# A mask moved from TensorE's accumulation to a GpSimd multiplication for one of two head groups, with a new order of the streams

## The chip, the cores and the metric

The kernel runs on one core of a Trainium2 chip. The metric is the device time of one execution in microseconds, here the median of the timed runs. A core has five engines that work through one instruction list each and wait for each other by semaphores: TensorE (PE in the profile), VectorE (DVE), ScalarE (ACT), GpSimd (POOL) and SyncE (SP), which here only issues DMAs. Products land in PSUM, of which this kernel uses eight banks of 128 x 512 float32.

## The reference

`x` holds 16 batches of 512 nodes with 256 features, `adj` is one 512 x 512 matrix of 0 and 1 (about 3% ones) for all. Four graph layers follow each other, each with a residual sum and a layer norm:

```python
x = _layernorm(x + _L0_gnn_ref(x, adj, ...))   # graph attention, one head of 128
x = _layernorm(x + _L1_gnn_ref(x, adj, ...))   # attention of 8 heads of 32, masked by adj
x = _layernorm(x + _L2_gnn_ref(x, adj, ...))   # linear, sum over neighbours
x = _layernorm(x + _L3_gnn_ref(x, adj, ...))   # graph attention, 4 heads of 256 and an output head, then a feed-forward block
```

The change touches the second layer alone:

```python
scores = jnp.einsum('bhqd,bhkd->bhqk', q, k) * scale
scores = jnp.where((adj == 0)[None, None, :, :], -jnp.inf, scores)
attn = jax.nn.softmax(scores, axis=-1)
out = jnp.einsum('bhqk,bhkd->bhqd', attn, v)
```

## The kernel before

The 512 nodes are four tiles of 128 (`t`), the eight heads of layer 2 are two groups of four (`g`, `hh`). Each batch passes through six streams: `pre` (start of layer 1), `mid` (rest of layer 1, layers 2 and 3), `second` (queries, keys and row maxima of head group 1), `back` and `att` (layer 4) and `tail` (last norms). `AHEAD` says by how many batches a stream is ahead of the others, so in one step `mid` works on batch i+1 while `back` and `att` work on batch i.

Each stream is a list of phases (lines 189 to 210), for example `st 1 0 0` (scores of group 1, tile 0). The string `TURNS` at line 23 merges the streams: "b3" takes the next three phases of `back`. The merged order, 148 phases, is the same for every engine and every step: each engine's generator emits its part of a phase at the phase's turn. So it sets TensorE's list and the lists of VectorE, ScalarE and GpSimd as well. The banks of PSUM are handed out along the same order (lines 260 to 267): a phase gets the bank that has rested longest.

Layer 2 computes its scores twice. First, `max_scores` gives raw scores with the query on the partitions, VectorE adds the mask `edge_bias` and takes each row's maximum (`row_maxima`, line 1072); `max_to_rows` spreads the maxima to a row. Then `scores` (line 645) computes them transposed, with the key on the partitions: for each tile of four heads 12 products (line 656), four that subtract the maximum (line 660), four that add the mask as identity times `edge_bias_t` (line 663). ScalarE takes the exponential (`exps1`, line 865) into `exp_a`, which has eight slots, so two tiles of four heads. `weigh` (line 666) multiplies them with the values and with ones, for the sum (phase `pv`); it waits for each head's exponential. Behind the last tile of a group, `weighted` on VectorE (phase `on`) divides by the sum in `o_t`.

Layer 4 works on each of its heads h in this way. `spread_g` (`g3`) and `spread_f` (`fb`) lay row terms into PSUM, VectorE's `mask_rows` between them takes a masked maximum and six small steps down to `low_f_lo`. In the phases `ab h j` ScalarE takes two exponentials (lines 835 and 839), VectorE their maximum (`larger`, line 1065), and GpSimd's `cut` (line 469) multiplies this by `edge_t`, the 0 or 1 as int32, on the bits of the float. TensorE's `attend` (line 579, phase `a3 h t`) waits at t=0 for all four cuts. An `elu` follows: reciprocal of the sum on VectorE (line 1221), exponential on ScalarE (`elu_exp`, line 923), two VectorE instructions (lines 1213 and 1216). Then come the transposition `ht h k` and, behind head 3, four products `val t` (line 784). `wh` computes a head's values. `x1`, `x2`, `x3` transpose the normalised rows into `xt` or `xu` and `q 0` computes queries and keys of group 0. `h0` and `g0` belong to `pre`, `w` (line 713) is layer 2's output product, `f` and `e` are the feed-forward products.

Of the kernel before, what the change touches and what calls it, by code (L numbers as in the profile page):

```python
# [9 lines left out]
I32 = mybir.dt.int32  # L10
ALU = mybir.AluOpType
# [7 lines left out]


AT_ONCE = {"mx": 2, "st": 4}
STREAMS = {"p": "pre", "m": "mid", "s": "second", "b": "back", "a": "att", "t": "tail"}
TURNS = ("b2 t m3 t b m b m t b2 m t b3 m4 b4 m b a2 m b m b a m b a m b2 s b a2 b m b s m a s2 a2 s m s2 a s b2 a b a s b m b3 "
         "m b m2 a2 m2 s b m a b m a b m a2 b2 m2 a2 m2 a m a m a m a2 m4 a2 m a b p2 m2 b2 m b2 m b p m a4 m2 p a m a p a2 p a "
         "p a p")


AHEAD = {"pre": 2, "mid": 1, "second": 1, "back": 0, "att": 0, "tail": -1}
# [26 lines left out]
def after(b, event):  # L55

    sem, n, step = event
    return sem, b * n + step
# [20 lines left out]
def gat_mix_program(nc, x, x_t, adj, adj_t, w0, a0, wq_t, bq, wk_t, bk, wv_t, bv, wo_t, bo, w2_t, b2, wh, ah, wout,  # L79
# [13 lines left out]
    with ExitStack() as ctx:  # L93
# [179 lines left out]
        def bank(key):  # L273
            return banks[place[key]]
# [61 lines left out]
        def exp1(g, t, hh):  # L336
            return exp_a[:, (t * HG + hh) % E1, :]
# [99 lines left out]
        def _(pool):  # L437
# [42 lines left out]
            def mid_stream(b):  # L480
                yield "stats0"
                root(b, 0)
                yield "x1"
                add_row(b, "bo", xa, xa, 1)
                yield "stats1"
                root(b, 1)
                yield "x2"
                for count in highest(b, *[product_of(("x", 2, k)) for k in range(KF)]):
                    pool.wait_ge(*count)
                for j in range(2):  # L490
                    pool.tensor_tensor(two(scaled_b2, j), row2("b2"),
                                       degree[:, 2 * j:2 * j + 2].unsqueeze(2).to_broadcast([P, 2, F]), ALU.mult)\
                        .then_inc(sig.raised("degree_b2", j), 1)
                for j in range(2):
                    pool.wait_ge(*after(b, sig.value("degree_b2", j)))
                    pool.tensor_tensor(two(xa, j), two(xa, j), two(scaled_b2, j), ALU.add).then_inc(sig.raised("with_b2", j), 1)
                yield "stats2"
                root(b, 2)
# [25 lines left out]
        def _(pe):  # L524
# [112 lines left out]
            def mid_stream(b):  # L637
# [7 lines left out]
                def scores(g, t, p):  # L645
                    heads = heads_of("st", p)
                    if t == 0 and p == 0:
                        pe.wait_ge(*after(b, moved(("mr", g))))
                    for hh in heads:
                        for count in highest(b, *free(b, ("st", g, t, hh))):  # L650
                            pe.wait_ge(*count)
                    products = [("k_hi", "q_hi"), ("k_hi", "q_lo"), ("k_lo", "q_hi")]
                    for i, (k_part, q_part) in enumerate(products):
                        for hh in heads:
                            at = slice(hh * D1, (hh + 1) * D1)
                            pe.matmul(bank(("st", g, t, hh))[:], qk_of[g][k_part][at, t * P:(t + 1) * P],  # L656
                                      qk_of[g][q_part][at, :], start=i == 0, stop=False)
                    for hh in heads:
                        at, key = slice(hh * D1, (hh + 1) * D1), ("st", g, t, hh)
                        pe.matmul(bank(key)[:], first_row_r[at, :], max_rows[at, g, :], start=False, stop=False)  # L660
                    for hh in heads:
                        key = ("st", g, t, hh)
                        pe.matmul(bank(key)[:], ident_b[:], edge_bias_t[:, t, :], start=False, stop=True)\  # L663
                          .then_inc(filled(key), 1)

                def weigh(g, t):
                    if t == 0:
                        for count in highest(b, *free(b, ("o", g)), *free(b, ("sum", g)), moved("v0"), moved("v1")):
                            pe.wait_ge(*count)
                    for hh in range(HG):  # L670
                        at, h = slice(hh * D1, (hh + 1) * D1), g * HG + hh
                        pe.wait_ge(*after(b, moved(("st", g, t, hh))))
                        last = pe.matmul(bank(("o", g))[at, :], vals_a[:, t, h * D1:(h + 1) * D1], exp1(g, t, hh),  # L673
                                         start=t == 0, stop=t == T - 1)
                    if t == T - 1:
                        last.then_inc(filled(("o", g)), 1)
                    for hh in range(HG):
                        at = slice(hh * D1, (hh + 1) * D1)
                        last = pe.matmul(bank(("sum", g))[at, :], ones[:], exp1(g, t, hh), start=t == 0, stop=t == T - 1)  # L679
                    if t < T - 1:  # L680
                        last.then_inc(sig.raised("weighed", (g, t)), 1)
                    else:
                        last.then_inc(filled(("sum", g)), 1)
# [618 lines left out]
```

## Time and profile before

| | |
|---|---|
| median of 3 runs | 3149.41 us (3148.51 to 3150.68) |
| the profiled execution | 3155.41 us |
| its span, first to last instruction | 3153.6 us |
| mean granted TensorE clock | 0.956 of full |
| PE busy | 2690.0 us, 17574 matmuls |
| DVE busy | 2045.1 us |
| ACT busy | 1227.8 us |
| POOL busy | 804.2 us, 640 instructions |
| DMA | 36.74 MB, mean 12 GB/s |

Busy time is what an engine's instructions took, overlaps counted once. Idle time ahead of an instruction is listed with the engine and line that ended it. A float32 matmul appears in the trace as two records, and a few matmul records are missing. The step shown below runs from 1335.6 to 1520.0 us after the span's start.

### The profile page before, as it was taken

To read this page: it belongs to the slowest core of one execution; us is meant where nothing else is said; L and a number is where in the kernel's file an instruction comes from. 1 tells how busy PE (TensorE), PEld (TensorE's weight loads), DVE (VectorE), ACT (ScalarE), POOL (GpSimd) and SP (SyncE) were. 2 spreads that over 40 slices of the span, in tenths; PEclk is the share of its full clock that TensorE was granted. 3 is DMA by queue.
4 is the path that set the end of the run, shared out by engine and by line. 5 is a ranking of instruction groups with operands and counts; after the bars stand their busy time and mean duration, and the time that the engine had idled before them with its cause. 6 is when DMAs were issued, how large, how long until landed. Compare 5 with 4: busy or idle time off the path is not lost.

```text
span 3153.6 us, 47634 instructions
## 1 busy us (share of the span) xinstructions
PE 2690.0 (85%) x17574; PEld 2017.7 (64%) x17668; DVE 2045.1 (65%) x5503; ACT 1227.8 (39%) x2273; POOL 804.2 (26%) x640
## 2 busy tenths in 40 slices
PE   0679989898898989889898988989899898989876
PEld 0447676766666676666667666666766666676664
DVE  3547585775858577584857758485675847567473
ACT  0224334353433435344343534435254343524341
POOL 0112231322313132231313222131322223132231
PEclk9889999999999999999999999999999998999997
DMA  3000000000000000000000000000000000000000
GB/s 122 7 14 1 15 7 1 21 1 14 8 11 11 1 21 1 14 8 8 14 1 20 2 14 8 8 14 1 14 8 14 8 8 14 1 7 8 1 8 7
DMA packets 29763, 36.74 MB, mean 12 GB/s; under 512 B 2272, under 2 KB 23648, under 8 KB 29536
## 3 DMA queue, kind: packets, MB, share of 16 engines
q1 hardware_dynamic: 29536, 33.69, 3.4%
q8 instruction: 145, 2.38, 0.3%
q14 instruction: 82, 0.67, 0.1%
HBM read 25.30 MB, written 8.39 MB: 11 GB/s over the span
## 4 chain that ended last, share of the span: by engine, by line
PE 54%; DVE 24%; ACT 8%; issue 8%; POOL 4%; SPq 1%; DMA 1%; DVEq 0%; another core or an unknown queue 0%; POOLq 0%; ACTq 0%
PE bank L587 12%; PE bank L546 10%; PE bank L784 7%; PE bank L561 4%; PE bank L673 4%; PE bank L679 3%; DVE bank L1077 3%; POOL exp_b L472 3%; PE bank L540 3%; DVE picked L1044 2%; PE bank L656 2%; PE bank L713 2%; DVE exp_b L1065 2%; PE bank L663 2%; PE bank L793 2%
## 5 line engine op out<-in xcount | busy, mean ns | idle before, releaser
L472 POOL TENSOR_TENSOR exp_b<-exp_b,edge_t 128x512 int32<-128x512 int32 x320 | 437.6, 1377 | 1274.7 <-DVE exp_b L1065 1274.7
L587 PE MATMUL bank<-vals_b,exp_b 128*128 128x257 f32 x2560 | 637.1, 393 | 70.3 <-POOL exp_b L472 64.6
L587 PEld LDWEIGHTS bank<-vals_b,exp_b 128*128 128x128 f32 x2560 | 472.4, 192 | 209.7 <-POOL exp_b L472 110.7
L923 ACT ACTIVATE h_sb<-bank,rden_g_b 128x256 f32<-128x256 f32 x320 | 152.2, 475 | 664.4 <-DVE rden_g_b L1221 664.4
L1065 DVE TENSOR_TENSOR exp_b<-exp_b,low_b 128x512 f32<-128x512 f32 x320 | 261.4, 832 | 143.1 <-ACT low_b L839 142.9
L1077 DVE CUSTOM_DVE_ANT_0 bank<-bank,edge_bias 128x512 f32<-128x512 f32 x512 | 338.7, 720 | 18.4 <-PE bank L605 18.4
L871 ACT ACTIVATE exp_a<-bank 128x512 f32<-128x512 f32 x512 | 265.9, 620 | 139.1 <-remote 95.4
L818 ACT ACTIVATE vals_b<-bank 128x512 f32<-128x512 f32 (+1 forms) x192 | 103.6, 546 | 474.8 <-PE bank L784 260.5
L1044 DVE CUSTOM_DVE_ANT_0 picked<-bank,edge_bias 128x512 bf16<-128x512 f32 x384 | 242.2, 687 | 71.2 <-PE bank L561 71.2
L784 PE MATMUL bank<-wo_sb,ht_all 128*128 128x259 f32 x1024 | 233.2, 382 | 13.3 <-ACT ht_all L818 13.3
L460 POOL TENSOR_TENSOR rstd_a<-var_eps_a,neg_half 128x4 f32<-128x4 f32 x48 | 50.9, 1060 | 711.5 <-DVE var_eps_a L1021 711.5
L1213 DVE TENSOR_SCALAR h_sb<-h_sb 128x256 f32<-128x256 f32 x320 | 113.8, 356 | 173.6 <-ACT h_sb L923 173.6
L784 PEld LDWEIGHTS bank<-wo_sb,ht_all 128*128 128x128 f32 x1024 | 191.7, 190 | 45.1 <-issue 16.6
L835 ACT ACTIVATE exp_b<-bank,fg_b 128x512 f32<-128x512 f32 x256 | 180.0, 703 | 68.7 <-PE bank L561 68.7
L1221 DVE RECIPROCAL rden_g_b<-bank 128x1 f32<-128x1 f32 x320 | 52.5, 164 | 201.8 <-PE bank L587 201.4
L839 ACT ACTIVATE low_b<-bank,fg_b 128x512 f32<-128x512 f32 x256 | 181.3, 708 | 0.0
L546 PE MATMUL bank<-wh_hi,xu_hi 128*128 128x256 f32 x512 | 163.3, 319 | 4.6 <-DVE max_c L1077 4.4
L1216 DVE SCALAR_TENSOR_TENSOR h_sb<-bank,rden_g_b,h_sb 128x256 f32<-128x256 f32 x320 | 154.8, 484 | 11.3
L605 PE MATMUL bank<-qk 32*128 32x512 f32 x512 | 145.7, 497 | 18.6 <-DVE max_c L1077 16.3
L546 PE MATMUL bank<-wh_lo,xu_hi 128*128 128x256 f32 x512 | 153.6, 300 | 0.0
L546 PE MATMUL bank<-wh_hi,xu_lo 128*128 128x256 f32 x512 | 153.0, 299 | 0.0
L1121 DVE RECIPROCAL o_t<-bank 128x512 f32<-128x512 f32 x32 | 107.5, 3358 | 68.0 <-PE bank L679 68.0
(185 smaller groups left out, 5459.7 us busy)
## 6 DMA issues: line engine op xcount, KB each, us to landing
x_t<-in_x_t SPq DMA_DIRECT2D x16, 512.0 KB, 3.6
xa<-in_x SPq DMA_DIRECT2D x16, 512.0 KB, 3.8
out<-h_sb SPq DMA_DIRECT2D x16, 512.0 KB, 2.9
exp_b<-in_adj SPq DMA_DIRECT2D x1, 1024.0 KB, 7.4
edge_t<-in_adj_t SPq DMA_DIRECT2D x1, 1024.0 KB, 9.5
wo_sb<-in_L_gnn_W_out SPq DMA_DIRECT2D x1, 1024.0 KB, 12.0
ht_all<-in_L_gnn_a_heads SPq DMA_DIRECT2D x4, 256.0 KB, 9.0
exp_a<-in_L_gnn_W_heads SPq DMA_DIRECT2D x2, 512.0 KB, 4.3
```

The costliest lines, as they stand in the source:

```text
L472: pool.tensor_tensor(high_exp(idx, j).bitcast(I32), high_exp(idx, j).bitcast(I32), edge_t[:, j, :], ALU.mult)\
L546: last = pe.matmul(dst, lhs[a](k), rhs[z](k), start=k == 0 and i == 0, stop=k == ks - 1 and i == 2)
L587: last = pe.matmul(bank(key)[:, i * width:(i + 1) * width], high_exp(idx, c)[:, t * P:(t + 1) * P], vals[:, c, 0:width], start=c == 0, sto ...
L784: last = pe.matmul(bank(key)[:, 0:F + 3], ht_all[:, c, t * P:(t + 1) * P], wo3_sb[:, c, :], start=c == 0, stop=c == H3 * KF - 1)
L835: act.activation(high_exp(idx, j), bank(("top", idx))[:], ACT.Exp, bias=f_and_g(idx)[1][:, j:j + 1])\
L839: act.activation(low_exp(idx, j), bank(("low", idx))[:], ACT.Exp, bias=f_and_g(idx)[2][:, j:j + 1])\
L871: act.activation(exp1(g, t, hh), bank(key)[:], ACT.Exp, scale=SCALE1).then_inc(emptied(key), 1)
L923: act.activation(h_sb[:, t, :], bank(key)[:, 1:F + 1], ACT.Exp, scale=row["b"]["rden_g"][:, t:t + 1])\
L1044: dve.tensor_tensor_reduce(picked[:, t % 2, :], bank(key)[:], edge_bias[:, t, :], 1.0, START_MAX, ALU.add, ALU.max, r["g_max"][:, t:t + 1] ...
L1065: dve.tensor_tensor(high_exp(idx, j), high_exp(idx, j), low_exp(idx, j), ALU.max)\
L1077: dve.tensor_tensor_reduce(bank(key)[:], bank(key)[:], edge_bias[:, t, :], 1.0, START_MAX, ALU.add, ALU.max, max_c[:, g, t, hh:hh + 1]).th ...
L1216: dve.scalar_tensor_tensor(h_sb[:, t, :], bank(key)[:, 1:F + 1], row["b"]["rden_g"][:, t:t + 1], h_sb[:, t, :], ALU.mult, ALU.max).then_in ...
```

## The change

For group 1 the mask matmuls of `scores` are left out, and the product that subtracts the maximum closes the accumulation. The exponential is then taken of unmasked scores, and GpSimd multiplies each head's 128 x 512 exponentials by `edge_t`, as `cut` does. `weigh` waits for this (`cleared`) in place of the exponential. Group 0 stays as it was. `TURNS` is a new string with the same phases.

```diff
+ADDED = (0,)
-TURNS = ("b2 t m3 t b m b m t b2 m t b3 m4 b4 m b a2 m b m b a m b a m b2 s b a2 b m b s m a s2 a2 s m s2 a s b2 a b a s b m b3 "
+TURNS = ("b2 t m3 t b2 m b m b t m b t b m3 b6 m2 a3 b m2 a m2 b2 s b2 a b a m b s b a m s a s2 a2 m s2 b s b2 s a2 m b3 m3 b2 a "
...
@@ GpSimd, mid_stream
                 add_row(b, "bo", xa, xa, 1)
+                for t in range(T):
+                    yield "st", 1, t, 0
+                    for hh in range(HG):
+                        pool.wait_ge(*after(b, moved(("st", 1, t, hh))))
+                        pool.tensor_tensor(exp1(1, t, hh).bitcast(I32), exp1(1, t, hh).bitcast(I32), edge_t[:, t, :], ALU.mult)\
+                            .then_inc(sig.raised("cleared", (t, hh)), 1)
                 yield "stats1"
@@ TensorE, scores
-                        pe.matmul(bank(key)[:], first_row_r[at, :], max_rows[at, g, :], start=False, stop=False)
-                    for hh in heads:
+                        shifted = pe.matmul(bank(key)[:], first_row_r[at, :], max_rows[at, g, :], start=False,
+                                            stop=g not in ADDED)
+                        if g not in ADDED:
+                            shifted.then_inc(filled(key), 1)
+                    for hh in heads if g in ADDED else ():
                         key = ("st", g, t, hh)
                         pe.matmul(bank(key)[:], ident_b[:], edge_bias_t[:, t, :], start=False, stop=True)\
                           .then_inc(filled(key), 1)
@@ TensorE, weigh
-                        pe.wait_ge(*after(b, moved(("st", g, t, hh))))
+                        pe.wait_ge(*after(b, moved(("st", g, t, hh)) if g in ADDED else sig.value("cleared", (t, hh))))
```

GpSimd's list for one step, before. `exp_b` is a cut of layer 4, `rstd` a norm's root, `xbb` and `h_sb` are rows with a bias added:

```order
L467 TENSOR_TENSOR xbb<-xb,beta_bc 128x512 x2
L467 TENSOR_TENSOR xa<-xa,bo_bc 128x512 x2
L460 TENSOR_TENSOR rstd_b<-var_eps_b,neg_half 128x4
L472 TENSOR_TENSOR exp_b<-exp_b,edge_t 128x512 x16
L460 TENSOR_TENSOR rstd_a<-var_eps_a,neg_half 128x4
L491 TENSOR_TENSOR exp_a<-b_bc,degree 128x512 x2
L496 TENSOR_TENSOR xa<-xa,exp_a 128x512 x2
L472 TENSOR_TENSOR exp_b<-exp_b,edge_t 128x512 x4
L460 TENSOR_TENSOR rstd_a<-var_eps_a,neg_half 128x4
L472 TENSOR_TENSOR exp_a<-exp_a,edge_t 128x512
```

The same in the new kernel, whose lines stand two to eleven further down (L474 is `cut`, L491 the mask of group 1):

```order
L469 TENSOR_TENSOR xbb<-xb,beta_bc 128x512 x2
L469 TENSOR_TENSOR xa<-xa,bo_bc 128x512 x2
L462 TENSOR_TENSOR rstd_b<-var_eps_b,neg_half 128x4
L474 TENSOR_TENSOR exp_b<-exp_b,edge_t 128x512 x14
L491 TENSOR_TENSOR exp_a<-exp_a,edge_t 128x512 x4
L474 TENSOR_TENSOR exp_b<-exp_b,edge_t 128x512
L491 TENSOR_TENSOR exp_a<-exp_a,edge_t 128x512 x4
L474 TENSOR_TENSOR exp_b<-exp_b,edge_t 128x512
L491 TENSOR_TENSOR exp_a<-exp_a,edge_t 128x512 x8
L462 TENSOR_TENSOR rstd_a<-var_eps_a,neg_half 128x4
L499 TENSOR_TENSOR exp_a<-b_bc,degree 128x512 x2
```

Of the 16 cuts of heads 0 to 3, the first 14 keep their place, the 15th and 16th now stand behind four and eight masks, and eight more masks follow.

TensorE's list for group 1, before, from the scores of tile 0 on. L656, L660 and L663 are one tile of scores, L673 and L679 one weighing, L587 with four matmuls one `a3` tile:

```order
L656 MATMUL bank<-qk 128x512 x12
L660 MATMUL bank<-max_rows,first_row_r 128x512 x4
L663 MATMUL bank<-edge_bias_t,ident_b 128x512 x4
L540 MATMUL bank<-ident,h_sb 128x128 x8
L673 MATMUL bank<-exp_a,vals_a 32x512 x4
L679 MATMUL bank<-exp_a,ones 32x512 x4
L656 MATMUL bank<-qk 128x512 x12
L660 MATMUL bank<-max_rows,first_row_r 128x512 x4
L663 MATMUL bank<-edge_bias_t,ident_b 128x512 x4
L587 MATMUL bank<-vals_b,exp_b 128x257 x8
L673 MATMUL bank<-exp_a,vals_a 32x512 x4
L679 MATMUL bank<-exp_a,ones 32x512 x4
```

The same place in the new kernel (L664 and L668 are the scores, L684 and L690 the weighing, L595 is `a3`, L548 a half of the transposition):

```order
L664 MATMUL bank<-qk 128x512 x12
L668 MATMUL bank<-max_rows,first_row_r 128x512 x4
L548 MATMUL bank<-ident,h_sb 128x128 x4
L684 MATMUL bank<-exp_a,vals_a 32x512 x4
L690 MATMUL bank<-exp_a,ones 32x512 x4
L664 MATMUL bank<-qk 128x512 x12
L668 MATMUL bank<-max_rows,first_row_r 128x512 x4
L548 MATMUL bank<-ident,h_sb 128x128 x4
L595 MATMUL bank<-vals_b,exp_b 128x257 x4
L684 MATMUL bank<-exp_a,vals_a 32x512 x4
L690 MATMUL bank<-exp_a,ones 32x512 x4
L595 MATMUL bank<-vals_b,exp_b 128x257 x12
```

The mask product is gone. Between the first weighing and the next scores nothing changes, the transposition is split in two, the first `a3` tile of head 3 stands ahead of the second weighing, and three further tiles follow that weighing before the scores of the last tile.

TensorE's list around `val` and x2, before (L784 is `val`, L713 `w`, L540 with xa the transposition x2, L561 with g_r is `g34`, L629 is `h0`):

```order
L540 MATMUL bank<-ident,h_sb 128x128 x8
L784 MATMUL bank<-wo_sb,ht_all 128x259 x8
L713 MATMUL bank<-wo_sb,o_t 128x256 x8
L784 MATMUL bank<-wo_sb,ht_all 128x259 x16
L540 MATMUL bank<-ident,xa 128x128 x8
L784 MATMUL bank<-wo_sb,ht_all 128x259 x8
L561 MATMUL bank<-ident_r,g_r 128x128 x4
L629 MATMUL bank<-w_sb,x_t 128x131 x8
```

And in the new kernel (L795 `val`, L724 `w`, L548 x2, L569 `g34`, L637 `h0`):

```order
L795 MATMUL bank<-wo_sb,ht_all 128x259 x8
L637 MATMUL bank<-w_sb,x_t 128x131 x4
L724 MATMUL bank<-wo_sb,o_t 128x256 x4
L795 MATMUL bank<-wo_sb,ht_all 128x259 x8
L724 MATMUL bank<-wo_sb,o_t 128x256 x4
L795 MATMUL bank<-wo_sb,ht_all 128x259 x16
L548 MATMUL bank<-ident,xa 128x128 x8
L569 MATMUL bank<-ident_r,g_r 128x128 x4
L637 MATMUL bank<-w_sb,x_t 128x131 x4
```

The transposition x2 moved from ahead of `val` 3 to behind it, directly ahead of `g34`, and `h0` and `w` were split.

At the start of a step, the second half of `wh` of head 0 moved from behind x1 to ahead of it. On VectorE the `mask_rows` of head 0 moved from behind `stats4` to ahead of it, and of the four maxima of head 0 one instead of two stands ahead of the first row maxima. Around the end of the last row maxima, the two `wh` halves of head 3 moved behind them, one of them behind the scores of tile 3 of group 0. At the end of a step, the maximum of `ab0 0` stands ahead of the norm `norm2`, and `ab0 2` ahead of `e 0`.

## Rows read from the trace of the kernel before

**Rows 1.** The page's first part: busy us, share of the span, instructions
```profile
PE 2690.0 (85%) x17574; PEld 2017.7 (64%) x17668; DVE 2045.1 (65%) x5503; ACT 1227.8 (39%) x2273; POOL 804.2 (26%) x640
```

**Rows 2.** Busy time by stretch: us, each engine, granted clock (PEclk), DMA
```profile
1335.60:1520.00 184.40, 165.71 (x1100) 124.57 (x1105) 125.39 (x339) 76.67 (x143) 50.02 (x39) 0.97 0.03 10
1367.00:1418.00 51.00, 47.60 (x314) 34.80 (x319) 43.44 (x128) 26.31 (x50) 11.92 (x10) 1.00 0.00 1
1344.80:1354.80 10.00, 6.48 (x30) 5.79 (x30) 8.57 (x21) 1.80 (x3) 4.84 (x4) 0.67 0.00 0
1361.90:1365.10 3.20, 3.20 (x17) 3.20 (x17) 2.17 (x6) 2.66 (x5) 0.77 (x1) 0.50 0.36 123
```

**Rows 3.** Waits of PE in one step: us, times, longest
```profile
PE bank L587 <- POOL exp_b L472: 3.7, 5, 1.2
PE bank L540 <- DVE xa L1026: 3.5, 1, 3.5
PE bank L587 <- POOL exp_a L472: 2.5, 2, 1.4
...
PE bank L656 <- DVE o_t L1124: 0.2, 1, 0.2
```

**Rows 4.** Timeline, PE: start, us, line, operation; second head group
```profile
1435.55 0.97 PE L656 MATMUL bank<-qk 32*128 32x512 f32 x12 [0.15 <-DVE o_t L1124]
...
1437.55 1.90 PE L587 MATMUL bank<-vals_b,exp_b 128*128 128x257 f32 x8
1439.38 0.98 PE L656 MATMUL bank<-qk 32*128 32x512 f32 x12
...
1440.53 1.04 PE L663 MATMUL bank<-edge_bias_t,ident_b 128*128 128x512 bf16 x4
1441.40 1.04 PE L540 MATMUL bank<-ident,h_sb 128*128 128x128 f32 x8
...
1449.43 2.43 PE L587 MATMUL bank<-vals_b,exp_b 128*128 128x257 f32 x10 [1.19 <-POOL exp_b L472]
...
1461.27 1.06 PE L673 MATMUL bank<-exp_a,vals_a 128*32 128x512 f32 x8
...
1463.12 1.09 PE L540 MATMUL bank<-ident,h_sb 128*128 128x128 f32 x8
1465.04 3.75 PE L784 MATMUL bank<-wo_sb,ht_all 128*128 128x259 f32 x16 [0.83 <-ACT ht_all L818]
```

**Rows 5.** Instructions of three lines: least/median/most ns
```profile
L1213 DVE TENSOR_SCALAR h_sb<-h_sb x320: 293/294/914, 271.3 to 3127.5; 128x256 f32<-128x256 f32 x160
...
L1065 DVE TENSOR_TENSOR exp_a<-exp_a x64: 679/1372/1754, 96.6 to 2817.2; 128x512 f32<-128x512 f32 x64
...
L472 POOL TENSOR_TENSOR exp_a<-exp_a,edge_t x64: 1262/1269/1712, 97.5 to 2818.6; 128x512 int32<-128x512 int32 x64
```

**Rows 6.** Timeline, ACT: exponentials of the first tile
```profile
1437.16 2.06 ACT L871 ACTIVATE exp_a<-bank 128x512 f32<-128x512 f32 x4
```

**Rows 7.** Timeline, PE: second head group of batch 0
```profile
173.35 1.16 PE L656 MATMUL bank<-qk 32*128 32x512 f32 x12 [3.42 <-DVE o_t L1124]
...
190.58 1.04 PE L679 MATMUL bank<-exp_a,ones 128*32 128x512 f32 x8
```

**Rows 8.** Timeline, DVE and PE: start of a step
```profile
1354.13 0.69 DVE L1008 TENSOR_TENSOR xt_lo<-bank,xt_hi 128x512 fp32r<-128x512 f32 x1 [0.16 <-ACT xt_hi L823]
...
1356.66 0.69 DVE L1044 CUSTOM_DVE_ANT_0 picked<-bank,edge_bias 128x512 bf16<-128x512 f32 x1
...
1355.84 0.45 PE L546 MATMUL bank<-xt_hi,wq_hi 128*128 128x512 f32 x1
...
1360.53 0.63 PE L561 MATMUL bank<-ident_r,top_f 128*128 128x128 f32 x4 [1.74 <-DVE low_f_lo L1059]
```

**Rows 9.** Timeline, PE: `g34` behind `val` 3
```profile
1484.93 0.63 PE L561 MATMUL bank<-ident_r,g_r 128*128 128x128 f32 x4 [1.29 <-DVE g_r L1031]
```

**Rows 10.** Timeline, PE: `a0` behind the last cut of a step
```profile
1523.58 2.61 PE L587 MATMUL bank<-vals,exp_a 128*128 128x129 f32 x21 [1.41 <-POOL exp_a L472]
```

More of the change, by code:

```diff
@@ L21 @@
 AT_ONCE = {"mx": 2, "st": 4}
+ADDED = (0,)
 STREAMS = {"p": "pre", "m": "mid", "s": "second", "b": "back", "a": "att", "t": "tail"}
-TURNS = ("b2 t m3 t b m b m t b2 m t b3 m4 b4 m b a2 m b m b a m b a m b2 s b a2 b m b s m a s2 a2 s m s2 a s b2 a b a s b m b3 "
-         "m b m2 a2 m2 s b m a b m a b m a2 b2 m2 a2 m2 a m a m a m a2 m4 a2 m a b p2 m2 b2 m b2 m b p m a4 m2 p a m a p a2 p a "
-         "p a p")
+TURNS = ("b2 t m3 t b2 m b m b t m b t b m3 b6 m2 a3 b m2 a m2 b2 s b2 a b a m b s b a m s a s2 a2 m s2 b s b2 s a2 m b3 m3 b2 a "
+         "m a m s m b2 a b m a b m a m b m a2 m a3 m a m a m a p m2 a m2 a m a m b p m2 b2 m b2 m b p m a4 m p a m a p m a2 p2 a "
+         "p a")
 AHEAD = {"pre": 2, "mid": 1, "second": 1, "back": 0, "att": 0, "tail": -1}
```

## The prediction

> **What bounds the kernel now.** The profiled execution took 3155.4 us with a span of 3153.6 us, and the median of the timed runs is 3149.4 us, so the sum is made on the profiled execution and 6.0 us are taken off at the end. I read the busy times first [rows 1]: TensorE leads with 85%, GpSimd stands at 26%. TensorE's queue is one list in program order, so what counts is its work plus every wait that ends last on it. One step of the merged order lasts 184.4 us, and TensorE is busy for 165.7 us of it [rows 2]. The waits of that step add up to 18.4 us in all (13 kinds), the largest being those for the cuts of GpSimd (3.7 and 2.5), for the first normalisation (3.5), for the row terms `low_f_lo` (1.7) and for `g_r` (1.3) [rows 3, 8, 9]. Therefore a microsecond of TensorE work removed is worth a microsecond per batch, and a new wait costs as much. I then laid the timelines of the engines side by side in the stretch of the second head group, which is where the change works.
>
> **Removed: 256 mask matmuls.** A mask group of four starts at 1440.53 and the next work at 1441.40, so four masks cost 0.87 us [rows 4]. There were four such groups in a batch for the second head group, 3.5 us, and 16 batches: 56 us of TensorE's time. Nothing hides them, since the next matmul follows at once.
>
> **Added: 256 multiplications on GpSimd.** The instruction is of the form of `cut` on exp_a, 1.27 us each (least and median 1.26 and 1.27 [rows 5]). 16 in a batch are 20.3 us. GpSimd's total, 804 us, rises by 325 to 340 us to some 36% of the span, so GpSimd is not the bound over the whole. It is one in the stretch: all 16 lie between the first score product of the second group and its last weighing, which is 27.6 us long before (1435.55 to 1463.12 [rows 4]), and the cuts of head 3 are in the same queue. In the new order GpSimd has cut 1 of head 3, four masks (t=0), cut 2, four masks (t=1), cut 3, eight masks (t=2 and 3).
>
> **The stretch walked through.** Times are from the start of its first score product, which still waits for `o_t` [rows 4], so its start doesn't move against what is ahead. A tile's scores without the mask take 1.15 us (1439.38 to 1440.53), one `a3` tile 1.85 (1437.55 to 1439.38), one weighing 1.85 (1461.27 to 1463.12), a half transposition 0.5 [rows 4]. (a) ScalarE begins the exponentials of t=0 at 2.35; before at 1.6 (1437.16 [rows 6]). The new order has VectorE's maximum of head 3 ahead of the reciprocal that `elu_exp` waits for, which costs 0.7. (b) GpSimd ends cut 1 at 4.45 and begins the masks of t=0 there. Up to the end of cut 3 it then runs ten instructions: 12.7 us. VectorE puts three instructions between them, one `elu` and two maxima; where they met before, GpSimd took up to 0.45 longer (1712 ns against 1262 [rows 5]). I take 1.2 us. Cut 3 ends at 4.45 + 12.7 + 1.2 = 18.35. (c) TensorE gets to the last matmul of the first `a3` tile of head 3 well before, at about 15, because it waits already in the first weighing (masks of t=0 end at 10.4). It goes on at 18.45 and ends that tile at 18.9. (d) Then come one weighing, three `a3` tiles and the scores of t=3 with no free choice left: 1.85 + 5.55 + 1.15, to 27.45. (e) The exponential of the first head is ready 0.75 later, the four masks of t=3 run until 28.2 + 5.1 = 33.3, the last weighing ends 1.2 after that, and `val` begins at 34.5. Before, `val` begins at 1465.04 - 1435.55 = 29.5 [rows 4], its 0.83 us wait included. So this stretch costs **+5.0 us a batch with the 3.5 us gain of the masks already in it**. The waits that remain are about 4 us in the first weighing, 3.5 at `a3`, 3 at the last. Without any meeting of VectorE and GpSimd it is +3.7. With 0.6 more at each of three meetings, it is +6.5.
>
> The meetings are visible before. The `elu` instruction L1213 takes 294 ns by the median and 914 ns at most, and the maximum L1065 on exp_a takes 1372 by the median and 679 at least [rows 5]; a GpSimd instruction before takes 1.27 us, and the longest of these are longer than the shortest by 0.6 to 1.1 us, a good part of one. The Trainium skill ("SBUF — State Buffer", Who interferes with whom) says that a VectorE instruction with two SBUF inputs, or in a two-port mode, and a GpSimd instruction block each other for the whole of the one that came first. The trace agrees. By full blocking of every meeting the stretch would cost +6.5 rather than +5.0, by none +3.7; it speaks against this change.
>
> In batch 0 nothing runs beside the stretch. Before, it goes from 173.35 to 191.5 (190.58 and 0.9 behind it) [rows 7]. After, the 16 masks run one behind the other from about 175.4: 175.4 + 20.3 + 1.1 = 196.8, so +5.4. The term is 15 x 5.0 + 5.4 = **+80 us**.
>
> **Moved: the order elsewhere.** (f) Before the transpositions of x1, `wh` of the second half now runs, in the 3.5 us wait for the normalisation, and the row terms of head 0 come ahead of `stats4` on VectorE. q0 can begin when `xt_lo` is there, 1354.13 + 0.69 = 1354.9, not 1355.84; the row terms begin at 1354.8 instead of 1356.66 and `fb0` at 1358.7 instead of 1360.53 [rows 8]: -1.8. VectorE is the limit for the 50 us behind it (43.4 busy of 51, and its idle time is mostly the 0.54 us hand-over to ScalarE in each `elu` [rows 2]), and one more maximum, 0.7, now comes behind the first row maxima. I keep -1.2 a batch. The bounds are 0 (the later `wh` halves of head 3 now stand behind the last row maxima, 2 x 1.4 us of cover lost) and -4 (half of the waits for cuts and banks gone besides). (g) The transposition x2 now stands behind `val` 3 and ahead of `g34`. `g34` waited 1.29 for `g_r` [rows 9]; 0.9 of it is now covered by x2's 0.9 us. -0.9 a batch, bounds 0 and -1.3. (h) At the end of a step VectorE has two maxima ahead of `e0`, but the last cut comes at the end of a chain on GpSimd of an addition and three cuts, each 1.27 plus a maximum; it still ends at about 1523.5, where TensorE waits 1.41 [rows 10]. 0. Sum: -2.1 x 16 = **-34 us**. No DMA moves: SyncE's queue waits for the same things.
>
> Sum: 3155.4 + 80 - 34 = 3201, less 6 = **3195 us, +1.5%**.
>
> **Rivals.** **The order gives it back.** 18.4 us of waits in a step are there to be won [rows 3]. It decides if the order saves more than (15 x 5.0 + 5.4) / 16 = 5.0 us a batch outside the stretch. For it: the x1 wait and the slower clock around it (0.67 and 0.50 of full in the two windows [rows 2]) hang together, and a shorter wait may bring the full clock sooner, some 1.6 us. Against it: VectorE's queue holds back the middle. At -7 outside and +3.9 inside it gives 3149 + 64 - 112 = 3101 to 3140. **GpSimd's masks are hidden wholly**, and the masks' 56 us come out with the order's 34: 3059. It needs cut 3 to be ready by about 10 us into the stretch; ten instructions of 1.27 alone don't fit. **The waits cost more than themselves.** Three waits of 3 to 4 us stand where there was 1.2; behind the 3.5 us wait of x1 the granted clock was 0.50 for 3.2 us [rows 2], costing about 1.6 us. With +6.5 in the stretch and one such window a batch: 3149 + 103 + 16 - 25 = 3243. **The change doesn't do what it says**: the order of the built kernel shows 16 masks on GpSimd and none of group 1 on TensorE, so this has no share.
>
> **The numbers.** Forecast (3165 to 3220) 0.58; costs more 0.13; about even, which is what is between, 0.10; order gives back 0.16; masks hidden 0.03. A difference of 0.2% is about what a measurement of this kernel tells from none. Faster 0.21, same 0.08, slower 0.71. The range 3128 to 3238 leaves out the hidden case, most of the lower half of the give-back and the top of the costly one.
>
> **What would show it.** The last weighing of group 1 should wait for GpSimd's masks for some 3 us and `a3` for cut 3 of head 3 for 3 to 4, each 15 times; between the first score product of the group and the next `val`, 34 to 35 us instead of 29.5; GpSimd busy at 1130 to 1150 us; TensorE's busy time 50 to 56 us less; `g34` with under 0.5 us of wait; x1's wait shorter by 1 to 2.5 us. The forecast is wrong if cut 3 ends before 15, or if the waits outside the stretch fall from 17 to under 12 us a step.

## The result and the profile after

| | before | changed |
|---|---|---|
| median | 3150.05 us (4 runs, beside the changed kernel) | 3222.3 us (3221.9 to 3231.0, 4 runs) |
| ratio to before | | 1.0233, 95% interval 1.0213 to 1.0254 |
| span of the profiled execution | 3153.6 us | 3229.2 us |
| the stretch of group 1, mean of batches 1 to 15 | 29.5 us | 36.0 us |
| from `val` to the next batch's stretch, mean | 155.4 us | 153.7 us |

The change costs 72 us. In this table the stretch is the one of the prediction: from the start of the first score product of group 1 to the start of the first `val` product. The two last rows are read from the starts in the timelines of all batches. The profiled execution of the changed kernel, 3231.0 us, is 9 us longer than the other three, at a mean granted clock of 0.937 against 0.941 and 0.942, so its trace holds somewhat more of the slow clock than they do.

The first part of the changed kernel's page, to be held against [rows 1]:

```profile
span 3229.2 us, 47393 instructions
...
PE 2771.9 (86%) x17412; PEld 2009.3 (62%) x17412; DVE 2106.1 (65%) x5503; ACT 1223.5 (38%) x2273; POOL 1154.3 (36%) x896
```

GpSimd's busy time rose by 350 us. TensorE issues 256 matmuls fewer and its busy time still **rose** by 82 us. (The counts differ by 162 only, since the trace of before lacks the records of 94 mask matmuls. By the mask matmuls' busy time in the run with the new order, 134.0 us against 112.1, these are worth 22 us, so the true rise is nearer 60.) The extra busy time isn't work. A weighing that waits for its masks head by head is recorded as busy for nearly all of the wait: over the run, line L684 is busy for 225.3 us, where the same products of before (L673) have 136.8, and L690 for 171.7 instead of 134.6. Half clock adds to it, but isn't the main part: the run with the masks of tile 1 behind cut 3, shown below, has the same busy time (2769.5 us) at a mean clock of 0.950.

One whole step, the two parts of a stretch and a part of the next step's stretch, by window; the columns are those of [rows 2], with the granted clock third from the end:

```profile
1370.60:1560.90 190.30, 171.53 (x1089) 124.01 (x1088) 129.25 (x339) 76.27 (x143) 72.01 (x56) 0.95 0.03 9
1468.12:1485.80 17.68, 12.44 (x86) 6.33 (x86) 6.70 (x10) 11.25 (x22) 15.81 (x13) 0.99 0.01 1
1485.30:1492.10 6.80, 6.25 (x22) 2.34 (x23) 1.24 (x3) 0.47 (x1) 5.47 (x5) 0.50 0.00 0
1662.00:1672.00 10.00, 8.41 (x52) 3.12 (x54) 4.91 (x7) 6.87 (x14) 9.23 (x7) 0.83 0.00 0
```

The step is 190.3 us instead of 184.4.

TensorE's waits in that step, against [rows 3]:

```profile
PE bank L595 <- POOL exp_b L474: 6.7, 7, 2.9
PE bank L548 <- DVE xa L1037: 2.2, 1, 2.2
...
PE bank L684 <- POOL exp_a L491: 1.2, 4, 0.6
PE bank L569 <- DVE low_f_lo L1070: 1.1, 1, 1.1
```

The wait for the cuts of layer 4 grew from 3.7 to 6.7, and a new one came up, for GpSimd's masks (L684 <- L491, 1.2 us in four pieces). The wait for the first normalisation fell from 3.5 to 2.2, and of the two waits for the cuts of `exp_a`, 2.5 us together, one of 1.4 is left. All waits of the step add up to 18.9 us, hardly more than the 18.4 of before, though the step is 5.9 us longer: what the two weighings lose is in the busy time.

TensorE's timeline in the stretch, against [rows 4]. It starts at 1468.12:

```profile
1468.12 0.97 PE L664 MATMUL bank<-qk 32*128 32x512 f32 x12 [0.15 <-DVE o_t L1135]
...
1471.92 0.97 PE L664 MATMUL bank<-qk 32*128 32x512 f32 x12 [0.67 <-ACT exp_a L882]
...
1474.52 0.33 PE L548 MATMUL bank<-ident,h_sb 128*128 128x128 f32 x1 [0.92 <-DVE h_sb L1227]
...
1474.78 1.40 PE L684 MATMUL bank<-exp_a,vals_a 128*32 128x512 f32 x4
1476.80 1.05 PE L684 MATMUL bank<-exp_a,vals_a 128*32 128x512 f32 x2 [0.62 <-POOL exp_a L491]
...
1479.86 0.97 PE L664 MATMUL bank<-qk 32*128 32x512 f32 x12
...
1485.85 1.22 PE L595 MATMUL bank<-vals_b,exp_b 128*128 128x257 f32 x2 [2.90 <-POOL exp_b L474]
1487.01 1.94 PE L684 MATMUL bank<-exp_a,vals_a 128*32 128x512 f32 x8
...
1490.58 6.22 PE L595 MATMUL bank<-vals_b,exp_b 128*128 128x257 f32 x24
...
1501.12 1.13 PE L684 MATMUL bank<-exp_a,vals_a 128*32 128x512 f32 x4
...
1505.49 3.78 PE L795 MATMUL bank<-wo_sb,ht_all 128*128 128x259 f32 x16
```

GpSimd's timeline in the same stretch (L474 is a cut, L491 the masks):

```profile
1471.27 1.28 POOL L474 TENSOR_TENSOR exp_b<-exp_b,edge_t 128x512 int32<-128x512 int32 x1 [1.34 <-DVE exp_b L1076]
1472.51 5.46 POOL L491 TENSOR_TENSOR exp_a<-exp_a,edge_t 128x512 int32<-128x512 int32 x4
1477.93 1.72 POOL L474 TENSOR_TENSOR exp_b<-exp_b,edge_t 128x512 int32<-128x512 int32 x1
1479.62 4.96 POOL L491 TENSOR_TENSOR exp_a<-exp_a,edge_t 128x512 int32<-128x512 int32 x4
1484.54 1.26 POOL L474 TENSOR_TENSOR exp_b<-exp_b,edge_t 128x512 int32<-128x512 int32 x1
...
1498.63 4.97 POOL L491 TENSOR_TENSOR exp_a<-exp_a,edge_t 128x512 int32<-128x512 int32 x4 [7.86 <-ACT exp_a L882]
```

Cut 2 and cut 3 of head 3 stand behind four masks each, cut 3 ends at 1485.80, and TensorE's last matmul of the `a3` tile starts at 1485.85 after 2.90 us of nothing. Inside this wait, at 1485.3, the granted clock falls to 0.50, the lower of the engine's two levels (1.2 GHz), and stays there until 1492.1: the weighing takes 1487.01 to 1490.58, 3.57 us, where it took 1.85 before. The first weighing, which waits for the masks of tile 0, takes 1474.78 to 1479.86, 5.1 us, and the last 1501.12 to 1505.49, 4.4 us, both without slow clock. One batch later the waits for cut 3, the exponentials and the transposition are the same, but the tail runs at full clock:

```profile
1677.35 0.70 PE L595 MATMUL bank<-vals_b,exp_b 128*128 128x257 f32 x2 [2.86 <-POOL exp_b L474]
1677.98 1.06 PE L684 MATMUL bank<-exp_a,vals_a 128*32 128x512 f32 x8
...
1679.84 5.47 PE L595 MATMUL bank<-vals_b,exp_b 128*128 128x257 f32 x24
...
1694.00 0.49 PE L795 MATMUL bank<-wo_sb,ht_all 128*128 128x259 f32 x1
```

There the weighing takes 1.86 and the stretch 34.4 us. The stretches of batches 1 to 15 alternate: seven of 37.3 to 37.4 us, six of 34.4 and two of 36.0. In the 34.4 us stretch that starts at 1659.61 the slow clock (0.83 over 1662 to 1672) lies on the first weighing, which waits for GpSimd's masks in any case.

### The profile page after: what moved, and what is told of

Read it like the earlier page. It is cut to its first block, busy times and chain, and to the rows that moved or that the text cites. A ratio compares the mean times of both kernels' runs of the same rounds, so it can differ in the third digit from the quotient of the medians.

```text
span 3229.2 us, 47393 instructions
## 1 busy us (share of the span) xinstructions
PE 2771.9 (86%) x17412; PEld 2009.3 (62%) x17412; DVE 2106.1 (65%) x5503; ACT 1223.5 (38%) x2273; POOL 1154.3 (36%) x896
## 4 chain that ended last, share of the span: by engine, by line
PE 47%; DVE 24%; POOL 13%; issue 8%; ACT 6%; SPq 1%; DMA 1%; DVEq 0%; POOLq 0%; ACTq 0%
PE bank L595 10%; PE bank L554 9%; POOL exp_a L491 7%; PE bank L795 7%; POOL exp_b L474 5%; DVE bank L1088 4%; PE bank L569 3%; PE bank L684 3%; PE bank L690 3%; PE bank L548 2%; DVE picked L1055 2%; PE bank L804 2%; DVE o_t L1132 2%; ACT h_sb L934 2%; PE bank L724 2%
## 5 line engine op out<-in xcount | busy, mean ns | idle before, releaser
L474 POOL TENSOR_TENSOR exp_b<-exp_b,edge_t 128x512 int32<-128x512 int32 x320 | 461.7, 1458 | 1009.9 <-DVE exp_b L1076 1009.9
L595 PE MATMUL bank<-vals_b,exp_b 128*128 128x257 f32 x2560 | 667.7, 405 | 125.1 <-POOL exp_b L474 110.7
L595 PEld LDWEIGHTS bank<-vals_b,exp_b 128*128 128x128 f32 x2560 | 479.6, 198 | 295.6 <-POOL exp_b L474 167.2
L491 POOL TENSOR_TENSOR exp_a<-exp_a,edge_t 128x512 int32<-128x512 int32 x256 | 326.0, 1306 | 153.0 <-ACT exp_a L882 153.0
L1076 DVE TENSOR_TENSOR exp_b<-exp_b,low_b 128x512 f32<-128x512 f32 x320 | 286.2, 915 | 71.5 <-ACT low_b L850 69.6
L684 PE MATMUL bank<-exp_a,vals_a 128*32 128x512 f32 x1024 | 225.3, 655 | 26.3 <-POOL exp_a L491 13.6
L1224 DVE TENSOR_SCALAR h_sb<-h_sb 128x256 f32<-128x256 f32 x320 | 127.1, 397 | 183.5 <-ACT h_sb L934 183.5
L795 PE MATMUL bank<-wo_sb,ht_all 128*128 128x259 f32 x1024 | 233.6, 383 | 0.8 <-ACT ht_all L829 0.8
L795 PEld LDWEIGHTS bank<-wo_sb,ht_all 128*128 128x128 f32 x1024 | 192.7, 189 | 43.0 <-issue 13.6
L690 PE MATMUL bank<-exp_a,ones 128*32 128x512 f32 x1024 | 171.7, 632 | 0.0
```

The source lines that it names most:

```text
L474: pool.tensor_tensor(high_exp(idx, j).bitcast(I32), high_exp(idx, j).bitcast(I32), edge_t[:, j, :], ALU.mult)\
L491: pool.tensor_tensor(exp1(1, t, hh).bitcast(I32), exp1(1, t, hh).bitcast(I32), edge_t[:, t, :], ALU.mult)\
L595: last = pe.matmul(bank(key)[:, i * width:(i + 1) * width], high_exp(idx, c)[:, t * P:(t + 1) * P], vals[:, c, 0:width], start=c == 0, sto ...
L795: last = pe.matmul(bank(key)[:, 0:F + 3], ht_all[:, c, t * P:(t + 1) * P], wo3_sb[:, c, :], start=c == 0, stop=c == H3 * KF - 1)
L1076: dve.tensor_tensor(high_exp(idx, j), high_exp(idx, j), low_exp(idx, j), ALU.max)\
```

## The experiments

The times are medians; "before" had 3151.0 us beside the first four runs and 3150.7 beside the others.

**The old order with GpSimd's masks.** Edit, to the changed kernel:

```diff
-TURNS = ("b2 t m3 t b2 m b m b t m b t b m3 b6 m2 a3 b m2 a m2 b2 s b2 a b a m b s b a m s a s2 a2 m s2 b s b2 s a2 m b3 m3 b2 a "
+TURNS = ("b2 t m3 t b m b m t b2 m t b3 m4 b4 m b a2 m b m b a m b a m b2 s b a2 b m b s m a s2 a2 s m s2 a s b2 a b a s b m b3 "
...
```

> The changed kernel with the string of turns of the kernel before: GpSimd masks group 1, nothing is reordered. Theory (GpSimd's queue in the stretch of group 1 is the cost, and the new order wins a little back): the stretch from the first score product of group 1 to val goes from 29.5 us to 34 to 37, the rest of a step stays at 154.9, so 3230 to 3255 us. Rival (the new order itself is what costs, the masks on GpSimd are a gain): near 3095 us, the time before less the 56 us of mask matmuls.

Measured: 3263.7 us, ratio 1.0362 (1.0347 to 1.0378). The stretch is 35.3 us by the mean, the rest 156.4. GpSimd's timeline in one stretch that starts at 1486.79, and TensorE's waits in it:

```profile
1490.53 5.48 POOL L491 TENSOR_TENSOR exp_a<-exp_a,edge_t 128x512 int32<-128x512 int32 x4
1495.97 1.28 POOL L474 TENSOR_TENSOR exp_b<-exp_b,edge_t 128x512 int32<-128x512 int32 x1
1497.22 5.85 POOL L491 TENSOR_TENSOR exp_a<-exp_a,edge_t 128x512 int32<-128x512 int32 x4
1503.04 2.48 POOL L474 TENSOR_TENSOR exp_b<-exp_b,edge_t 128x512 int32<-128x512 int32 x2
```

```profile
PE bank L595 <- POOL exp_b L474: 4.2, 1, 4.2
PE bank L795 <- ACT ht_all L829: 0.8, 1, 0.8
```

The two cuts from 1503.04 on are cuts 2 and 3. `a3` waits 4.2 us, until cut 2 is done and TensorE goes on at 1504.35; cut 3 ends 18.7 us into the stretch. Here too the clock is slow in every stretch for a part (0.90 to 0.95 by the mean of each). The masks on GpSimd cost 113 us in the old order, before any reordering. The time is 9 us above the upper end that I gave, since the rest of a step became 1 us longer, which I hadn't foreseen. The rival, that the new order is what costs, falls.

**The new order with TensorE's masks.** Edit, to the kernel before: the old `TURNS` replaced by the new one, nothing else.

> The kernel before with the new string of turns: masks of both groups on TensorE, only the order is new. Theory: the rest of a step falls by about 1.9 us as in the changed kernel, the stretch stays at 28.5 to 30 us, so 3105 to 3130 us, faster than the kernel before. Rival (the order costs): slower than 3150, near 3220.

> The new order with all masks on TensorE again, beside the kernel with tile 2 on GpSimd: 3090 to 3094 us.

Measured: 3091.7 us, ratio 0.9817 (0.9801 to 0.9834), and 3091.7 us again (ratio 0.981, 0.9782 to 0.9838) beside the kernel with tile 2 on GpSimd. TensorE's timeline of one stretch, score products and the `val` behind it:

```profile
1410.19 0.97 PE L656 MATMUL bank<-qk 32*128 32x512 f32 x12 [0.15 <-DVE o_t L1124]
...
1414.02 0.98 PE L656 MATMUL bank<-qk 32*128 32x512 f32 x12
...
1436.90 1.36 PE L784 MATMUL bank<-wo_sb,ht_all 128*128 128x259 f32 x5
```

There is no wait in it beyond the 0.15 us for `o_t`: 26.7 us instead of 29.5. The waits of 1.19 and 0.83 us of [rows 4] are gone. The new order alone is worth 59 us, more than the 20 to 45 that I had expected of it. So the changed kernel is two changes of opposite sign: the order gains 59 us, and moving 256 masks to GpSimd in that order costs 131. By the two traces, whose spans differ by 65 us, 42 lie in the 15 stretches (2.8 us each), 17 in the rest of the steps (1.2 us each) and 6 at the two ends.

**The changed kernel without any masks in group 1.** The exponentials of group 1 stay unmasked, the maxima stay masked. Edit, to the changed kernel:

```diff
-                for t in range(T):
-                    yield "st", 1, t, 0
-                    ...
-                        pe.wait_ge(*after(b, moved(("st", g, t, hh)) if g in ADDED else sig.value("cleared", (t, hh))))
+                        pe.wait_ge(*after(b, moved(("st", g, t, hh))))
```

> The changed kernel without the 256 multiplications: group 1 is left unmasked in its exponentials (its maxima stay masked), and the weighing waits for the exponential. It prices all that GpSimd's masks cost. Theory: stretch near 26 us, rest of a step as in the changed kernel (153 to 154), 3060 to 3085 us. Rival (the waits come from the new order or from VectorE): above 3120 us.

Measured: 3067.2 us in a single execution, stretch 25.5 us, rest 153.9. So GpSimd's masks cost 155 us against none at all. And TensorE's masks cost only 24.5 us in this order (3091.7 - 3067.2), not the 56 us of their matmuls, although TensorE's busy time does fall by 54 us (2723.7 to 2669.8). The timeline of the stretch says why:

```profile
1400.04 0.97 PE L658 MATMUL bank<-qk 32*128 32x512 f32 x12 [0.15 <-DVE o_t L1129]
...
1403.84 0.97 PE L658 MATMUL bank<-qk 32*128 32x512 f32 x12 [0.67 <-ACT exp_a L876]
...
1406.29 1.06 PE L678 MATMUL bank<-exp_a,vals_a 128*32 128x512 f32 x8 [0.51 <-ACT exp_a L876]
...
1425.55 0.70 PE L789 MATMUL bank<-wo_sb,ht_all 128*128 128x259 f32 x2
```

Without the masks the scores of tile 1 wait 0.67 us for exponentials, and the first weighing 0.51. The mask matmuls of the first tiles had covered the time that ScalarE needs: the first weighing begins 6.25 us into the stretch, and with the masks it began at 6.39, although the two groups ahead of it took 1.74. Of 3.5 us removed in a stretch, 1.2 come through.

**Masks of tile 1 behind cut 3 in GpSimd's list.** Edit, to the changed kernel:

```diff
                 for t in range(T):
-                    yield "st", 1, t, 0
+                    if t != 2:
+                        yield "st", 1, 2 if t == 1 else t, 0
```

> The changed kernel with one move in GpSimd's list alone: the four masks of tile 1 stand behind cut 3 of head 3 and no longer ahead of it. Same instructions. Theory (order of the queue): cut 3 ends at 12 to 13 us into the stretch, not 17.7, the 2.9 us wait at a3 goes; the second weighing then waits for its masks, the stretch falls by 1.5 to 3 us, 3175 to 3200 us. Rival (GpSimd's total work in the stretch decides, whatever its order): within 8 us of the changed kernel.

Measured: 3200.1 us, ratio 1.0158 (1.0143 to 1.0173), all 15 stretches 33.8 us. GpSimd in a stretch that starts at 1457.19:

```profile
1461.58 5.46 POOL L492 TENSOR_TENSOR exp_a<-exp_a,edge_t 128x512 int32<-128x512 int32 x4
1466.99 2.98 POOL L474 TENSOR_TENSOR exp_b<-exp_b,edge_t 128x512 int32<-128x512 int32 x2
1469.92 9.92 POOL L492 TENSOR_TENSOR exp_a<-exp_a,edge_t 128x512 int32<-128x512 int32 x8
1484.11 4.98 POOL L492 TENSOR_TENSOR exp_a<-exp_a,edge_t 128x512 int32<-128x512 int32 x4 [4.27 <-ACT exp_a L883]
```

The cuts 2 and 3 now run together and end at 1469.97, 12.8 us into the stretch. No cut is waited for in it, only masks, 1.6 us in six pieces. The same instructions on the same engine, in another order, are 22 us faster. It is at the upper end of what I expected: against the 34.4 us of the better batches the stretch is 0.6 us shorter, and the other 1.6 of the mean come because the long kind of 37.4 us is gone, with the 2.9 us wait. The granted clock is 1.00 in 13 of the 15 stretches and 0.95 in two. The last weighing still waits for its own four masks. GpSimd stands idle for 4.27 us ahead of them, so no order of its queue helps there.

**GpSimd's masks at half the width.** The second half of each row stays unmasked. Edit, to the changed kernel:

```diff
-pool.tensor_tensor(exp1(1, t, hh).bitcast(I32), exp1(1, t, hh).bitcast(I32), edge_t[:, t, :], ALU.mult)
+pool.tensor_tensor(exp1(1, t, hh)[:, 0:N // 2].bitcast(I32), exp1(1, t, hh)[:, 0:N // 2].bitcast(I32), edge_t[:, t, 0:N // 2], ALU.mult)
```

> The changed kernel with GpSimd's masks of group 1 on the first 256 of 512 columns alone (the other half of the exponentials stays unmasked). Same waits and hand-overs, half the work on GpSimd. Theory (the length of GpSimd's instructions adds up in its queue ahead of cut 3 and ahead of the last weighing): one mask takes about 0.7 us, the stretch is near 27 us, 3080 to 3105 us. Rival (a fixed price for each hand-over from ScalarE to GpSimd to TensorE): the stretch stays above 32 us, over 3160 us.

Measured: 3099.1 us in a single execution, stretch 27.9 us. What one mask takes, least, median and most in ns:

```profile
L491 POOL TENSOR_TENSOR exp_a<-exp_a,edge_t x256: 715/734/1198, 175.5 to 2890.2; 128x256 int32<-128x256 int32 x128
```

The hand-overs are all still there, and 123 of the 155 us are gone. What costs is the length of the instructions in the queue: the median fell by 0.54 us (from 1278 to 734 ns), and the stretch by 6.5 us against 34.4, 8.1 against the mean.

**Filler in TensorE's waits.** Edit, to the changed kernel; the filler's results are overwritten by the bank's next user:

```diff
+                        if idx == 4 and t == 0 and c == T - 1:
+                            for count in highest(b, *free(b, ("a3", 3, 1))):
+                                pe.wait_ge(*count)
+                            for _ in range(12):
+                                pe.matmul(bank(("a3", 3, 1))[:], ident_b[:], edge_bias_t[:, 0, :], start=True, stop=True)
...
+                        if g == 1 and t == 0 and hh >= 2:
+                            for count in highest(b, *free(b, ("st", 1, 2, 0))):
+                                pe.wait_ge(*count)
+                            for _ in range(3):
+                                pe.matmul(bank(("st", 1, 2, 0))[:], ident_b[:], edge_bias_t[:, 0, :], start=True, stop=True)
```

> The changed kernel with matmuls that nobody reads in TensorE's two longest waits of the stretch: twice three in the first weighing, twelve ahead of the wait for cut 3 of head 3, each 128x512 in bf16, 0.21 us. Theory (half of the stretches are 37.4 us long and not 34.4 because the waits are followed by a stretch at half clock): the granted clock stays at full in the stretch, every stretch is 34 to 34.8 us, 3190 to 3210 us. Rival (the slow clock comes from elsewhere, or the waits cost only themselves): lengths of 34.4 and 37.4 as before, within 6 us of the changed kernel or slower.

Measured: 3214.0 us, ratio 1.0197 (1.0172 to 1.0221). 13 of the 15 stretches are 34.4 us long and two 35.8, mean 34.6 instead of 36.0. By window, the whole of a stretch and the part behind the wait for cut 3:

```profile
1465.62:1499.99 34.37, 32.42 (x203) 15.86 (x203) 11.33 (x22) 16.28 (x32) 25.73 (x20) 1.00 0.00 1
1483.00:1488.00 5.00, 5.00 (x31) 2.73 (x30) 1.89 (x4) 0.47 (x1) 5.00 (x5) 1.00 0.00 0
```

And the timeline there (L597 is the filler, L694 the weighing's first half):

```profile
1480.86 2.75 PE L597 MATMUL bank<-edge_bias_t,ident_b 128*128 128x512 bf16 x12
1483.45 0.61 PE L600 MATMUL bank<-vals_b,exp_b 128*128 128x257 f32 x2
1483.98 1.07 PE L694 MATMUL bank<-exp_a,vals_a 128*32 128x512 f32 x8
```

Where TensorE works through the wait, the clock stays at full and the longer kind of stretch is all but gone. That supports the slow clock as a consequence of the waits. The total says it less clearly: it fell by 8 us between the medians, the two ratios' intervals overlap (1.0213 to 1.0254 and 1.0172 to 1.0221), and it missed my range of 3190 to 3210. Between the profiled spans it fell by 16. The 15 stretches give 21 of it, and 5 are given back: the ways to the first stretch and through batch 0 are 4.6 us longer and the rests of the steps 2.8 (three of them have 1.7 us more between `val` and the first `a0` product), the end 2.2 shorter. What makes them so isn't known.

**Only tile 2 masked on GpSimd.** Edit, to the changed kernel:

```diff
-ADDED = (0,)
+ON_POOL = ((1, 2),)
...
-                for t in range(T):
+                for t in [t for g_, t in ON_POOL]:
                     yield "st", 1, t, 0
...
-                    for hh in heads if g in ADDED else ():
+                    for hh in () if (g, t) in ON_POOL else heads:
```

and the same test in the other two places.

> The new order with all masks on TensorE but those of tile 2 of group 1, the one tile whose weighing stands far behind its scores in TensorE's list. Theory (a mask on GpSimd costs nothing where the weighing comes over 10 us behind the scores): stretch 26.0 to 26.7 us, no wait for GpSimd in it, 3078 to 3092 us, at or a little below the new order with TensorE's masks. Rival (any mask on GpSimd blocks VectorE and the cuts): 3095 to 3115 us.

Measured: 3087.6 us (3082.9 to 3088.7), ratio 0.9792 (0.9767 to 0.9816). What a mask takes, and what TensorE's weight loads waited for them in the whole run:

```profile
L491 POOL TENSOR_TENSOR exp_a<-exp_a,edge_t x64: 1257/1278/1335, 183.8 to 2863.3; 128x512 int32<-128x512 int32 x64
...
  PEld bank L684: 1.1, 1
```

The stretch is 26.2 us instead of 26.7, and the masks hold up next to nothing where the weighing comes far behind: one wait in the whole run. It is the fastest kernel that masks everything, 63 us below before and 4 below the new order with all masks on TensorE; the two intervals overlap, so these 4 us rest on the stretch of the traces (0.5 us x 15) more than on the medians.

| kernel | median us | stretch | rest of a step |
|---|---|---|---|
| before | 3150.1 | 29.5 | 155.4 |
| changed | 3222.3 | 36.0 | 153.7 |
| old order, masks on GpSimd | 3263.7 | 35.3 | 156.4 |
| new order, masks on TensorE | 3091.7 | 26.7 | 154.2 |
| masks of tile 1 behind cut 3 | 3200.1 | 33.8 | 153.9 |
| new order, no masks in group 1 | 3067.2 | 25.5 | 153.9 |
| masks at half width | 3099.1 | 27.9 | 153.2 |
| filler | 3214.0 | 34.6 | 153.9 |
| tile 2 alone on GpSimd | 3087.6 | 26.2 | 153.9 |

## Why the prediction was right, step by step

The forecast was 3195 us, slower by 45. Measured are 3222.3, slower by 72. Sign and mechanism hold: the masks stand ahead of cuts in GpSimd's queue, and the same instructions in another order of it, or at half the width, cost less. The size is too small, and one term carries most of the difference. The time lies 2 us above the 3165 to 3220 to which I gave 0.58, in what I had called "costs more", at 0.13, and within the whole range of 3128 to 3238.

**The stretch walked through** came out within 0.8 us at every mark, in a batch at full clock. Cut 1 ended at 4.43 us (forecast 4.45), the masks of tile 0 at 9.85 (10.4), cut 3 at 17.68 (18.35). That TensorE ended this `a3` tile at 18.9 as forecast is a coincidence of the batch with the slow clock: the wait ended 0.7 us sooner and the last matmuls, at half clock, were longer; at full clock it is 18.4. In that batch `val` starts at 34.4 (forecast 34.5), and this agreement is in part luck as well: the last four masks end at 32.5, 0.8 us sooner than forecast, and the last weighing ends 1.9 us behind them, not 1.2. The waits in order: 0.67 us for the exponentials' banks and 0.92 for the transposition, which I hadn't counted, then 3.2 in the first weighing (5.1 us instead of 1.85), 2.9 at `a3` and 2.5 in the last weighing (4.4 instead of 1.85). I had put 4 to the first weighing, 3.5 to `a3` and 3 to the last.

**VectorE and GpSimd meeting** was priced at 1.2 us up to cut 3. Ten instructions of 1.27 us from cut 1's end would end at 17.1; they ended at 17.7, so some 0.6. The `elu` instruction shows the meeting:

```profile
L1224 DVE TENSOR_SCALAR h_sb<-h_sb x320: 293/294/1287, 274.6 to 3203.1; 128x256 f32<-128x256 f32 x160
```

Its longest is now 1287 ns, 0.99 us more than its median, against 914 and 0.62 more in [rows 5]; a GpSimd mask takes 1278. The reading of the Trainium skill (SBUF — State Buffer, "Who interferes with whom") that I weighed, full blocking of every meeting and +6.5 for the stretch, isn't borne out as a price here: the mean stretch did grow by 6.5, but 1.6 of that is the clock, and up to cut 3 the meetings cost about half of the 1.2 us that I took.

**The mis-sized term is the clock behind the waits.** I kept it out of the sum and made it a rival (one slow window of 1.6 us a batch, for 0.13; its sum took 16 us for the 16 windows, which are 26, so it should have read 3253 and not 3243). It fell on the exposed part of the stretch in about half of the batches, 3.0 us each time: 36.0 - 34.4 = 1.6 us by the mean, 24 us over 15 batches. The filler run shows the long stretches going when the waits are filled. What decides in which batches the clock falls there stays open. With it, the stretch term is 15 x 6.5 = 97 and 5 for batch 0 (the way from its stretch to the next grew from 155.7 to 160.9), together 102 where I had 80. With the -27 of the next paragraph, 3155.4 + 102 - 27 - 6 is 3224.

**The order elsewhere** was -34 and is about -27: -1.76 in each of 14 rests, -2.9 ahead of the first stretch, +0.6 behind the last. (f) From the last wait in `a0` to the stretch it is 95.6 us instead of 96.9 by the mean of the batches, so 1.3 shorter; I had kept 1.2. (From the first `a0` product on, the step shown is 2.4 shorter, 97.5 instead of 99.9, but 0.9 of that is the wait for a cut at `a0` that went, and the steps alternate here too, 94.9 and 96.0 from the last wait on.) From `val` to that last wait it is 58.1 instead of 58.55: 0.45 shorter, where (g) and (h) had 0.9 together. So it is here that the forecast was too large. The 0.9 us at `g34` came and went. TensorE's timeline, against [rows 9]:

```profile
1524.91 0.63 PE L569 MATMUL bank<-ident_r,g_r 128*128 128x128 f32 x4
...
1530.86 0.63 PE L569 MATMUL bank<-ident_r,top_f 128*128 128x128 f32 x4 [1.08 <-DVE low_f_lo L1070]
```

`g34` waits for nothing, but `fb4` behind it waits 1.08 us for `low_f_lo`, where it had no wait before. Between the two, TensorE has half of `h0` less to do (2.0 us of it before, 1.1 now), and VectorE's `mask_rows` begins 1.5 us behind `g34`'s start (1526.44) instead of 0.95, as the two `xt_lo` of x2 now stand between them (1525.24 to 1526.5). I looked only as far as the wait that vanished. (h) was 0, and the 1.41 us wait at the end of the step is still there.

**Removed: 256 mask matmuls.** I called their 56 us of work unhidden. As work they were; as time they are worth 24.5 us in the new order, because ScalarE's exponentials come due behind them. In my sum this did no harm, as the walk didn't book the 56 us but followed each engine. The masks' busy time is as I had it (54 us between the two runs of the new order, with TensorE's masks and without), yet in the list of what would show the forecast right, "busy time 50 to 56 us less" is wrong in sign, because the waiting weighings are recorded as busy.

**The rivals.** "The order gives it back" asked for more than 5.0 us a batch outside the stretch, and there it is 1.8. The order alone does win 59 us, but most of it (42 us) inside the stretch, and there GpSimd's queue takes it back. The sign that I had set for this, waits outside the stretch falling from 17 to under 12 us a step, came to 13. "Masks hidden wholly" gave 3059, and the kernel without masks ran at 3067. "The waits cost more than themselves" is partly what happened.

## What to carry to other kernels

Moving work to an engine that is 26% busy costs what its queue makes of it: add up the instructions that stand ahead of the first one somebody waits for, not the engine's total. A removed instruction on the busiest engine is worth its time only as far as the next operand isn't already due later, so walk each engine's list through the stretch rather than booking counts. When an order and a placement are changed together, run each alone: here the order was worth -59 us, and the placement +131 in the new order and +113 in the old.

## What the runs showed of the hardware

- A wait of 2.9 us on TensorE inside a stretch full of work had the granted clock fall to 0.50 before its end, for 6.8 us, in one batch, and was followed by full clock in the next; the lengths of the stretches alternate between 37.4 and 34.4 us over the first 13 of 15. In the two batches looked at, the slow part falls once on exposed work and once on a weighing that waits anyway.
- TensorE's busy time rose by 82 us while it issued 256 matmuls fewer: a weighing of 1.85 us that waits for its operands head by head takes 5.1 us and is recorded as busy for 4.3 of them.
- With twelve unread 128x512 matmuls in the 2.9 us wait and six in the first weighing, the granted clock behind the wait was 1.00 in the batch shown, and 13 of 15 stretches took 34.4 us.
- GpSimd's int32 multiplication takes 1278 ns at 128x512 and 734 ns at 128x256. If it grows evenly with the width, about 0.19 us of it doesn't depend on it (2 x 734 - 1278, an estimate).
